# Gated attention on one Trainium2 core: features, scores and outputs by whole blocks of 512 tokens in place of tiles of 128

**Profiler page.** How to read it: one execution, slowest core, us unless ns; L and a number is a source line. 1 busy time by engine, 2 the same in 40 slices (tenths; PEclk the granted TensorE clock), 3 DMA queues, 4 the chain that set the end, 5 groups by cost and what they waited for, 6 DMA issues and landing times.

```text
span 890.8 us, 13653 instructions
## 1 busy us (share of the span) xinstructions
PE 876.8 (98%) x4932; PEld 715.0 (80%) x4932; DVE 622.5 (70%) x1169; ACT 398.9 (45%) x658; POOL 348.9 (39%) x328
## 2 busy tenths in 40 slices
PE   9999999999999999999999999999999999999996
PEld 8887888877788888888778887888877888888885
DVE  5956754587998798798679747766688787644323
ACT  5644434544444643633564546253532364322223
POOL 0401300014776444444234463725348242734342
PEclk9999999999999999999999999999999999999999
DMA  8542021203100000000010200010300553141421
GB/s 293 182 121 96 18 89 37 84 13 111 45 25 1 0 1 1 1 1 0 1 48 1 78 30 1 1 48 2 119 25 1 172 189 124 52 139 48 141 95 47
DMA packets 43540, 55.24 MB, mean 62 GB/s; under 512 B 6449, under 2 KB 24658, under 8 KB 43474
## 3 DMA queue, kind: packets, MB, share of 16 engines
q1 hardware_dynamic: 41650, 50.16, 17.4%
q0 software_dynamic: 1824, 4.22, 1.4%
HBM read 43.83 MB, written 10.53 MB: 61 GB/s over the span
## 4 chain that ended last, share of the span: by engine, by line
PE 66%; DVE 5%; issue 2%; POOL 2%; ACT 2%; DMA 1%; DVEq 0%; ACTq 0%; POOLq 0%
PE ps L41 15%; PE ps L43 14%; PE ps L42 14%; PE ps L2413 8%; PE ps L2414 8%; DVE acc L1785 2%; PE ps L2559 2%; PE ps L2468 1%; PE ps L2566 1%; PE ps L2541 1%; DMA xsel<-x,sel 1%; POOL routed_pairs L2242 0%; PE ps L2647 0%; POOL xsel L2252 0%; PE ps L2528 0%
## 5 line engine op out<-in xcount | busy, mean ns | idle before, releaser
L1785 DVE SCALAR_TENSOR_TENSOR acc<-ps,gu_scale,acc 128x512 f32<-128x512 f32 x264 | 197.5, 748 | 46.4 <-ACT acc L1483 26.3
L2413 PE MATMUL ps<-xt_hi,gu_val 128*128 128x512 f32 x352 | 140.2, 398 | 1.8 <-PEq L169 0.4
L2414 PE MATMUL ps<-xt_lo,gu_val 128*128 128x512 f32 x352 | 137.3, 390 | 0.0
L2313 POOL TENSOR_TENSOR fsg<-fsg,acc 128x512 f32<-128x512 f32 x44 | 59.2, 1346 | 110.4 <-DVE acc L1785 106.4
L1483 ACT ACTIVATE acc<-ps,gu_scale 128x512 f32<-128x512 f32 x88 | 60.7, 690 | 89.4 <-PE ps L2414 89.2
L2413 PEld LDWEIGHTS ps<-xt_hi,gu_val 128*128 128x128 f32 x352 | 66.0, 187 | 25.3 <-DVE acc L1785 8.3
L2318 POOL TENSOR_TENSOR fh_lo<-fsg,fh_hi 128x512 fp32r<-128x512 f32 x44 | 59.6, 1355 | 42.9 <-ACT fh_hi L1495 42.9
L2414 PEld LDWEIGHTS ps<-xt_lo,gu_val 128*128 128x128 f32 x352 | 66.1, 188 | 12.2
L2379 POOL TENSOR_TENSOR mh_lo<-mh,mh_hi 128x512 fp32r<-128x512 f32 x31 | 42.0, 1356 | 66.5 <-ACT mh_hi L1712 66.3
L41 PE MATMUL ps<-dn_hi,fh_hi 128*128 128x512 f32 x172 | 67.6, 393 | 0.0
L42 PE MATMUL ps<-dn_hi,fh_lo 128*128 128x512 f32 x172 | 67.1, 390 | 0.0
(11 more groups left out here) (324 smaller groups left out, 2177.7 us busy)
## 6 DMA issues: line engine op xcount, KB each, us to landing
mw_raw<-in_w SPq DMA_DIRECT2D x16, 512.0 KB, 3.7
a_nib<-in_gate_up_packed SPq DMA_DIRECT2D x88, 64.0 KB, 2.4
x<-x SPq DMA_DIRECT2D x16, 256.0 KB, 3.3
mw_raw<-x SPq DMA_DIRECT2D x8, 512.0 KB, 4.3
out<-mw_raw SPq DMA_DIRECT2D x8, 512.0 KB, 3.0
xt_raw<-in_xT SPq DMA_DIRECT2D x3, 1024.0 KB, 4.9
x<-in_x SPq DMA_DIRECT2D x3, 1024.0 KB, 5.3
a_nib<-in_down_packed SPq DMA_DIRECT2D x8, 256.0 KB, 3.2
```

Of the source, the lines that this page charges most:

```text
L1785: dve.scalar_tensor_tensor(out=a[:, :], in0=ps[:, FG + c, :], scalar=gu_scale[:, part * IT + j, c:c + 1], in1=a[:, :], op0=ALU.mult, op1=A ...
L2313: pool.tensor_tensor(f_sg[k % 2][:, :], f_sg[k % 2][:, :], acc[1][k % 2][:, :], ALU.mult).then_inc(s_h, 1)
L2413: pe.matmul(ps[:, FG + c, :], gu_val[:, o, c, :], xt_hi[b % 2][:, c, :], start=True, stop=False)
L2414: pe.matmul(ps[:, FG + c, :], gu_val[:, o, c, :], xt_lo[b % 2][:, c, :], start=False, stop=True).then_inc(s_gu, 1)
```

**Timings so far.**

| | us |
|---|---|
| time, median of 3 runs | 891.89 (891.66 to 893.07) |
| profiled execution | 894.03 |
| its span | 890.8 |
| TensorE busy in the span | 876.8 (98%) |
| VectorE busy | 622.5 (70%) |
| ScalarE busy | 398.9 (45%) |
| GpSimd busy | 348.9 (39%) |

**Task.**

```python
def step(S, inp):                       # a chunk of C = 64 tokens
    qh, kh, vh, Bh = inp
    Blast = Bh[:, -1, :]
    D = Bh[:, :, None, :] - Bh[:, None, :, :]
    A = jnp.einsum('bid,bjd,bijd->bij', qh, kh, jnp.exp(D))
    A = jnp.where(tril, A, 0.0)
    o_intra = jnp.einsum('bij,bjv->biv', A, vh)
    o_inter = jnp.einsum('bid,bdv->biv', qh * jnp.exp(Bh), S)
    kd = kh * jnp.exp(Blast[:, None, :] - Bh)
    S_new = S * jnp.exp(Blast)[..., None] + jnp.einsum('bjd,bjv->bdv', kd, vh)
    return (S_new, o_intra + o_inter)
x = hidden_states
q = jax.nn.softmax(x @ Wq.T, axis=-1)
k = jax.nn.sigmoid(x @ Wk.T)
gf = jax.nn.log_sigmoid(-k)
o = _gla_chunk(q, k, x, gf)
go = o @ Wog.T + x @ Wig.T
on = o * lax.rsqrt(jnp.mean(o * o, axis=-1, keepdims=True) + EPS) * g_norm_w
o = on * (go * jax.nn.sigmoid(go))
return o @ Wo.T
```

**Patch.** The transposes, the scores, the mask and the outputs of a block are each done once for its four tiles. Keys and queries are transposed together, so a tile takes two transposes in place of three, and the features of the next block are transposed ahead of the last gate product of this one. The outputs from the states of all tiles come first, those from the masked scores behind them, into the same banks. The state after a sequence's last tile is no longer made. ScalarE copies the outputs from PSUM to SBUF in four copies of 512 columns, then rounds them to the high part from SBUF; VectorE takes the low part from SBUF too. GpSimd no longer joins the parts: it squares four tiles of 512 columns and adds them up. The gate and projection banks, and the order of the work on all engines, follow from this. Below are the new lines with what stands around them; the old lines are those of the listing above.

```diff
+        keys_t = put("keys_t", [P, BLK], 148)
+        queries_t = put("queries_t", [P, BLK], 150)
+        q_rows = [put(f"q_rows{i}", [P, BLK], at_) for i, at_ in enumerate((168, 66))]
+        at = put("gat", [P, TB, P], 194)
         state = [put(f"state{i}", [P, P], 104 + i / 2) for i in range(TB)]
+        sq = [put(f"o_squares{i}", [P, BLK], at_) for i, at_ in enumerate((184, 102))]
+        sq_sum = put("o_square_sums", [P, BLK], 106)
...
+        kq_pair = put("kq_pair", [P, TB, 2, 2, DK], 200)
...
+            return (Y, UP, 0, 1)[m] if n == 0 else (Y, 0, Y, 1)[m]
...
+            return 2 + t % 2 if n == LAST else (Y, UP)[t % 2]
 
         def x_bank(k, c):
+            return FG + c if k <= NBLK + 1 else (F, AS)[c % 2]
+
+        def q_rows_bank(n):
+            return Q_ROWS if n else AS
+
+        def states_before(n):
+            return (2 * TB - 1) * (n // 2) + TB * (n % 2)
+
+        def new_states(n):
+            return TB if n % 2 == 0 else TB - 1
...
+            def take_keys(n):
+                act.wait_ge(s_ftt, n + 1)
+                act.wait_ge(s_a, n)
+                act.activation(keys_t[:, :], ps[:, F, :], ACT.Copy).then_inc(s_pt, 1)
+                act.activation(queries_t[0:2 * DK, :], ps[2 * DK:P, F, :], ACT.Copy).then_inc(s_pt, 1)
+
+            def take_queries(n):
+                act.wait_ge(s_qst, n + 1)
+                act.wait_ge(s_in, n)
                 if n:
+                    act.wait_ge(s_wl, 3)
+                act.activation(q_rows[min(n, 1)][:, :], ps[:, q_rows_bank(n), :], ACT.Copy).then_inc(s_qt, 1)
+
+            def take_o(n, j):
+                act.wait_ge(s_o, n + 1)
+                act.wait_ge(s_p, KC * n)
+                act.wait_ge(s_osc, KC * n)
+                act.activation(o_f[:, j, :], ps[:, j, :], ACT.Copy).then_inc(s_of, 1)
+
+            def o_high(n, j):
+                act.wait_ge(s_of, KC * n + j + 1)
                 act.wait_ge(s_go, KC * n)
+                act.activation(o_hi[:, j, :], o_f[:, j, :], ACT.Copy).then_inc(s_oh, 1)
...
+            take_keys(0)
+            take_queries(0)
+            for t in range(TB):
+                rows.take(act, LAST, t, ps[:, FY + t, :], s_dn)
             for n in range(NBLK):
                 if n == 0:
+                    rows.squares(act, LAST, range(TB))
+                    weight_high(WOG)
+                elif n == LAST:
+                    pair_weights(0)
+                for j in range(KC):
+                    take_o(n, j)
+                for j in range(KC):
+                    o_high(n, j)
+                if n == 0:
+                    take_qk(1)
                 elif n < LAST:
+                    for c in range(KC):
+                        x_high(NBLK + n + 1, c)
                     take_qk(n + 1)
+                else:
+                    upper_half(0)
+                    upper_half(1)
                 if n < LAST:
+                    exponentials(n + 1)
                     softplus(n + 1)
                 silu(n, 0)
                 if n == 0:
+                    fold_norm_w(range(2))
                 p_high(n, 0)
                 silu(n, 1)
                 if n < LAST:
                     decays(n + 1)
                 p_high(n, 1)
+                if n == 0:
+                    fold_norm_w(range(2, KC))
                 silu(n, 2)
                 p_high(n, 2)
+                if n < LAST:
+                    take_keys(n + 1)
+                    take_queries(n + 1)
                 silu(n, 3)
                 p_high(n, 3)
...
+            def mask(n):
+                dve.wait_ge(s_a, n + 1)
+                dve.tensor_tensor(at[:, :, :], ps[:, AS, :].rearrange("p (t s) -> p t s", t=TB),
+                                  const.upto[:, :].unsqueeze(1).to_broadcast([P, TB, P]), ALU.mult).then_inc(s_at, 1)
+
+            def next_states(n):
                 dve.wait_ge(s_su, n + 1)
+                dve.wait_ge(s_in, n)
+                for t in range(new_states(n)):
+                    new = ps[:, UP, t * P:(t + 1) * P]
+                    if n % 2 == 0 and t == 0:
+                        dve.tensor_copy(state[0][:, :], new).then_inc(s_s, 1)
+                    else:
+                        dve.wait_ge(s_s, states_before(n) + t)
+                        dve.scalar_tensor_tensor(out=state[t][:, :], in0=state[t - 1][:, :], scalar=dec[:, t:t + 1],
+                                                 in1=new, op0=ALU.mult, op1=ALU.add).then_inc(s_s, 1)
+
+            def o_low(n, j):
+                dve.wait_ge(s_oh, KC * n + j + 1)
+                dve.tensor_tensor(o_lo[:, j, :], o_f[:, j, :], o_hi[:, j, :].bitcast(F32), ALU.subtract).then_inc(s_ol, 1)
...
             for n in range(NBLK):
+                next_states(n)
+                mask(n)
+                if n == 0:
+                    for i in range(2 * (IT - ROWS_LAST), 3 * TB + 1):
+                        rows.step(dve, LAST - 1, i)
+                    rows.mean_square(dve, LAST)
+                    weight_low(WOG)
+                elif n == 1:
+                    rows.add_residual(dve, LAST, 0)
+                if n:
+                    residual(n - 1, 0)
                 if n == 1:
+                    rows.add_residual(dve, LAST, 1)
+                elif n == LAST:
+                    rank(0, 2)
+                for j in range(KC):
+                    o_low(n, j)
+                if 0 < n < LAST:
+                    x_low(NBLK + n + 1, 0)
+                    x_low(NBLK + n + 1, 1)
+                if n:
+                    residual(n - 1, 1)
+                    residual(n - 1, 2)
+                if 0 < n < LAST:
+                    x_low(NBLK + n + 1, 2)
+                    x_low(NBLK + n + 1, 3)
+                elif n == LAST:
+                    rank(0, 3)
+                if n:
+                    residual(n - 1, 3)
+                    variance(n - 1)
+                if n == 1:
+                    rows.add_residual(dve, LAST, 2)
+                    rows.add_residual(dve, LAST, 3)
                     rows.variance(dve, LAST)
                 if n == LAST:
+                    for t in range(4, NT8):
+                        rank(0, t)
                 elif n:
                     softmax_and_sigmoid(n + 1)
                 else:
+                    q_shift(1)
+                    k_sigmoid(1)
                     q_normalise(1)
...
+            def sum_squares(n, j):
+
+                i = KC * n + j
+                q = sq[j % 2] if j else sq_sum
                 pool.wait_ge(s_of, i + 1)
+                if j == 0:
+                    pool.wait_ge(s_ss, n)
+                ins = pool.tensor_tensor(q[:, :], o_f[:, j, :], o_f[:, j, :], ALU.mult)
+                if j:
+                    ins.then_inc(s_osq, 1)
+                    pool.wait_ge(s_osq, (KC - 1) * n + j)
+                    pool.wait_ge(s_osc, i)
+                    ins = pool.tensor_tensor(sq_sum[:, :], sq_sum[:, :], q[:, :], ALU.add)
+                ins.then_inc(s_osc, 1)
...
             def outputs_left(i):
+                pe.wait_ge(s_of, i)
 
             def transpose_qk(n):
                 pe.wait_ge(s_qkf, n + 1)
...
                                     const.ones[:, 0:1], start=True, stop=True)
                 ins.then_inc(s_sum, 1)
 
+            def transpose_features(n):
                 pe.wait_ge(s_ft, n + 1)
+                pe.wait_ge(s_pt, 2 * n)
+                if n == 0:
                     pe.wait_ge(s_acc, 3 * unit(NBLK, 0, 0))
                     pe.wait_ge(s_xtl, KC * (NBLK + 1))
+                else:
+                    outputs_left(TB * n)
+                for t in range(TB):
+                    ins = pe.transpose(ps[:, F, t * P:(t + 1) * P], kq_pair[:, t, :, :, :].rearrange("p b a d -> p (b a d)"), const.ident[:, :])
+                ins.then_inc(s_ftt, 1)
+                for t in range(TB):
+                    ins = pe.transpose(ps[:, q_rows_bank(n), t * P:(t + 1) * P], q_state[:, t, :, :].rearrange("p r d -> p (r d)"), const.ident[:, :])
+                ins.then_inc(s_qst, 1)
 
             def updates(n):
+                pe.wait_ge(s_s, states_before(n))
+                if n:
+                    pe.wait_ge(s_sg, KC * n - 2)
+                    pe.wait_ge(s_r, TB * (n - 1))
+                for t in range(new_states(n)):
                     for j in range(KC):
                         ins = pe.matmul(ps[j * DK:(j + 1) * DK, UP, t * P:(t + 1) * P], k_end[:, t, :], x[n][:, t, j * P:(j + 1) * P],
                                         start=True, stop=True, skip_group_check=True)
                 ins.then_inc(s_su, 1)
 
+            def scores(n):
+                pe.wait_ge(s_pt, 2 * n + 2)
+                pe.wait_ge(s_ms, n)
+                if n == 0:
+                    pe.wait_ge(s_pz, 1)
+                    pe.wait_ge(s_qt, 1)
+                for t in range(TB):
```

(273 more changed lines are left out.)

113 lines of the change are left out of this document (14 added, 99 removed).

**Effect.** The kernel now needs 0.53% more time.

The changed kernel takes 896.95 us, median of 5 runs (896.65 to 897.81), against 891.77 us before in the same comparison: a ratio of 1.0053, 95% interval 1.0042 to 1.0064. It is slower by some 5 us where about 5 us of gain were forecast. The profiled span went from 890.8 to 896.0 us.

A forecast was written before the change was run, and what follows sets the result against it. The prediction took TensorE to bound the stage: about 10 us less work and 2 us of old waits, less 7.5 us of new waits, gave 4.5 to 6 us faster. It forecast 886.5 us, between 882 and 892.

The forecast's parts named there:

- TensorE bounds the stage: Whole stage: TensorE is busy for 159.66 of 160.00 us, so only its own work or a new wait moves the end.
- The work that falls: TensorE: fewer transposes, shape changes and updates, and block 0's outputs no longer split, together about 10 us less.
- fewer changes between tile shapes: TensorE: each change costs about 0.2 us; making them once per block instead of once per tile gives back 4 us.
- the 1.7 us forecast for them: TensorE's transposes: one per tile goes, 16 in all at 0.11 us each, saving 1.7 us.
- 0.42 us for a tile's two score matmuls: TensorE: two score instructions behind a state product group take 0.42 us, twice what two transposes take.
- Two us of old waits in the last block go: Last block: 2 us of waits already there before the change were counted on to vanish.
- The wait in block 0: Block 0: queries and keys copied near 5.8 us after the outputs, 2.8 us of gate product to fill, 3 us wait.
- The waits in the later blocks: Later blocks: transposes of x and last projections wait for VectorE's lower parts and residuals, about 1.2 us each, near 3.5 us.
- strongest way to the other side: Whole-block handovers make TensorE wait 3 us in every block, ranks delay the gather 5 us; near 895 us; slower: 0.13.
- The gather of the selected rows: Last block: the gather lands some 2 us earlier, less than TensorE gains, and takes back about 1 us.
- the forecast's own sum of 4.5 us less: Whole kernel: 12 us of gains less 7.5 us of new waits, the low end of 4.5 to 6 us faster.

**Why the prediction was wrong.**

**The main cause.** The change has VectorE take the low part of the outputs from two SBUF operands while GpSimd squares the same outputs in SBUF. The low parts of 512 columns then took a median of 1634 ns in place of 684 (the first of each block still 0.69 us, the other three 1.5 to 1.8), and the four of a block 5.5 us in place of about 2.5 without the contention. With the low part read from PSUM again, and nothing else changed but what TensorE must wait for before it reuses the banks, it took 680 ns and the kernel 884.8 us; with the SBUF operands kept and GpSimd's squares held back until the low parts were done it took 685 ns and the kernel 885.2 us; the changed kernel takes 896.95. So this one meeting of two engines costs about 12 us, slow clock behind the waits included, and turns a gain of over 7 us into a loss of 5. The Trainium skill, SBUF — State Buffer, section "Who interferes with whom", says that a VectorE instruction with two SBUF inputs contends with a GpSimd instruction that reads SBUF, and that one with at most one SBUF input, outside the 2-port perf modes, does not. The traces agree: a median of 1634 ns against 685 alone, and 680 ns with one operand in PSUM beside the same squares.

**TensorE bounds the stage: right.** It was busy for 197 of 200 us before, and what its waits and its slow clock add up to is the time lost, within 1 us (the account below).

**The work that falls, forecast at 10 us: right, a little high.** TensorE's busy time is 876.8 us before and 868.3 us in the kernel with the low part from PSUM, which gives TensorE the same instructions as the change and keeps its clock: 8.5 us less. Counted from each product's start to the next one's, the state products went from 7.3 to 4.0 us, the outputs from masked scores from 16.9 to 14.5 and the scores from 4.3 to 3.6. The counts of these three are the same, so this part came from the order, as the forecast of fewer changes between tile shapes has it. The transposes gave the 1.7 us forecast for them. The forecast took 0.42 us for a tile's two score matmuls, from the chain of waits; from start to start they took 0.27 us on average, so they had less to give back.

**Two us of old waits in the last block go: right.** The waits of 1.5 us for the mask and 0.8 us for the low part are no longer there.

**The wait in block 0, forecast at 3 us behind ScalarE's eight passes: the place was right, the size was 1.9 us, and the reason was half of it.** The eight passes and the copy of queries and keys behind them took 4.6 us, where 5.8 were forecast. With the copy of queries and keys put ahead of the eight passes, TensorE waited 2.6 us for the low part instead, and 1.3 us before the next features, and the kernel was no faster (898.6 us). So the slow low parts held block 0 up as well.

**The waits in the later blocks, forecast at about 1.2 us each: this is the step that failed.** The prediction had TensorE's transposes of x and last projections wait for VectorE's low parts and residuals, and summed these waits to 3.5 us. They measured 2.5, 2.5 + 0.3 and 3.4 us, 8.6 in all. It named the right engine to wait for, but no row stands behind its 1.2 us, and it put nothing on the low part's operand having moved to SBUF beside GpSimd's squares, though the diff showed both. With the contention taken away, the waits of these three blocks came to 1.0 us (low part from PSUM) and 0.9 us (squares held back). So the prediction's strongest way to the other side, 3 us of wait in every block from the handovers by whole blocks, came near in size, but not for that reason: the handovers by themselves were cheaper than forecast.

**The clock was left out: a second step that failed, a term put at nothing without a reason.** With the waits of 1.9, 2.45 and 3.4 us the granted clock fell from 1.00 to 0.50, from the 2.4 to the 1.2 GHz level, for 3 to 4 us behind the first two and for nearly 7 us from within the third. It shows as busy time: 873.4 us in the changed kernel against 868.3 for the same instructions at full clock, 5.1 us more. The Trainium skill, TensorE: Matmul & The Clock Gate, section "What's actually happening", says that a gate sets the clock by how busy TensorE has lately been, at half rate when it has been idle; the trace agrees for three waits, with 0.50 behind them and 1.00 again later, but behind a fourth, of 2.46 us, it shows 1.00 throughout. With the waits filled by products whose results are overwritten, the clock stayed at 1.00 and the kernel was some 2 us faster (ratio 1.0034 against 1.0053), not 5. Part of this is that in block 0 the slow time had stood ahead of another wait, of 1.3 us; the rest stays open.

**The gather of the selected rows, forecast to take back 1 us: no part of the loss.** Neither the kernel before (0.3 us) nor the changed one (none) waited much for it, as TensorE came to these rows 5 us later, not earlier. Where it came earlier, it waited for them for 1.6 us with the squares held back, but not with the low part from PSUM, though it then came to them 8 us earlier than before the change.

**The account, for the profiled executions.** 8.5 us less work, 10.5 less 2.8 or 7.7 us more waits, and 5.1 us of slow clock make 4.3 us more; the spans differ by 5.2. For the kernel with the low part from PSUM, 8.5 us less work and 0.7 us more waits make 7.8 us less; the spans differ by 7.7. Against the forecast's own sum of 4.5 us less, the waits of the later blocks were 5.1 us over, the clock 5.1 us, and the work fell by 1.5 us too little; block 0, the gather and the old waits were together 2.9 us better than forecast.

**What to carry to other kernels.**

When a change moves an operand from PSUM to SBUF, ask of VectorE's instruction whether it now has two SBUF inputs, and what GpSimd reads at that time: count a row of such instructions at about twice its length (5.5 us in place of 2.5 here), and keep one input in PSUM or put the two engines one behind the other. Before many small handovers are made into one of a whole block, price the chain behind the last item with the lengths that it will have beside what the other engines then run, not with those of before. And where TensorE is the limit, a new wait of about 2 us may cost more than itself, since the clock can fall behind it, as it did here behind waits of 1.9 and 2.45 us.

**What the runs showed that was not expected.**

The clock does not fall behind each wait of such a length. It fell behind waits of 1.9, 2.45 and 3.4 us in the changed kernel, but not behind its 2.46 us in block 2; nor behind 2.5 us in block 0 with the low part from PSUM, nor behind 1.9 us at the same place with the squares held back. With the copy of queries and keys put first it was the other way round: no fall behind 2.45 us in block 1, one behind 2.45 us in block 2. The five executions of the changed kernel differ too: their mean granted clock was 0.990 to 0.996, their spans 896.0 to 894.9 us. So what the clock costs a kernel with a few such waits is partly luck, and the 5.1 us are those of one execution.

Both engines pay for the contention, but not alike: VectorE's low part went from 0.68 to 1.63 us, GpSimd's square from 1.04 to 1.49 us and its addition from 1.29 to about 1.6 us. The instruction that starts just before the other engine's is not slowed: the first low part of each block took 0.69 us, and the addition that starts behind it 1.6.

Small float32 products in short groups cost far more than their count: two state products or four took 0.42 or 0.43 us when they stood alone between other shapes, and 56 of them 4.2 us, 0.075 each, once a block's were in one run. TensorE's busy time by group is not the time that a group takes, as neighbours overlap: the score, state and output products fell by 10.3 us in that count, by 6.3 from start to start, and the whole kernel's TensorE time by 8.5.
